# A gated linear attention layer with experts: gate sums by a scan on VectorE, second norm on ScalarE, new order of the work

**Profile.** How to read it: one execution, slowest core, us unless ns; L and a number is a source line. 1 busy time by engine, 2 the same in 40 slices (tenths; PEclk the granted TensorE clock), 3 DMA queues, 4 the chain that set the end, 5 groups by cost and what they waited for, 6 DMA issues and landing times. The chain is left out here.

```text
span 266.4 us, 6021 instructions
## 1 busy us (share of the span) xinstructions
PE 255.4 (96%) x1984; PEld 238.1 (89%) x1984; DVE 189.4 (71%) x458; ACT 176.6 (66%) x366; POOL 114.0 (43%) x136
## 2 busy tenths in 40 slices
PE   6799999999999999999999999899999999999994
PEld 6697888989979989889889798899999999999994
DVE  4667777787787778877876968456766667676653
ACT  3477666775975885686768731487777788778741
POOL 4332343163261461331411432276766767676500
PEclk9799999999999999999999999999999999999999
DMA  4795742101102102001001001594758494750211
GB/s 126 127 372 195 182 198 43 42 0 42 43 1 46 38 13 56 15 0 42 0 2 39 0 2 41 171 361 144 252 170 319 174 329 170 249 201 0 80 42 39
DMA packets 11674, 29.08 MB, mean 109 GB/s; under 512 B 1408, under 2 KB 6272, under 8 KB 11648
## 3 DMA queue, kind: packets, MB, share of 16 engines
q1 hardware_dynamic: 10880, 26.51, 29.1%
q0 software_dynamic: 768, 2.23, 4.8%
HBM read 24.54 MB, written 4.19 MB: 108 GB/s over the span
## 5 line engine op out<-in xcount | busy, mean ns | idle before, releaser
L496 POOL TENSOR_TENSOR e_lo<-raw,e_hi 128x512 fp32r<-128x512 f32 (+1 forms) x42 | 54.7, 1310 | 28.8 <-ACT e_hi L507 28.7
L1049 PE MATMUL bank<-x_hi,e_hi 128*128 128x256 f32 x176 | 49.4, 281 | 0.0
L1051 PE MATMUL bank<-x_hi,e_lo 128*128 128x256 f32 x176 | 49.2, 280 | 0.0
L1050 PE MATMUL bank<-x_lo,e_hi 128*128 128x256 f32 x176 | 49.2, 280 | 0.0
L507 ACT ACTIVATE e_hi<-raw 128x512 fp32r<-128x512 f32 (+2 forms) x96 | 47.3, 499 | 0.1
L1014 DVE TENSOR_TENSOR bank<-am,bank 128x256 f32<-128x256 f32 (+1 forms) x48 | 20.6, 430 | 25.9 <-ACT am L685 24.0
L507 ACT ACTIVATE o_hi<-bank 128x256 fp32r<-128x256 f32 (+1 forms) x64 | 28.1, 439 | 13.0 <-PE bank L1131 7.8
L1049 PEld LDWEIGHTS bank<-x_hi,e_hi 128*128 128x128 f32 x176 | 33.4, 190 | 0.0
L1050 PEld LDWEIGHTS bank<-x_lo,e_hi 128*128 128x128 f32 x176 | 33.1, 188 | 0.0
L1051 PEld LDWEIGHTS bank<-x_hi,e_lo 128*128 128x128 f32 x176 | 33.1, 188 | 0.0
L685 ACT ACTIVATE am<-bank 128x256 f32<-128x256 f32 (+1 forms) x48 | 18.3, 381 | 19.7 <-PE bank L1051 18.9
(11 more groups left out here) (126 smaller groups left out, 685.8 us busy)
## 6 DMA issues: line engine op xcount, KB each, us to landing
raw<-w SPq DMA_DIRECT2D x16, 768.0 KB, 5.2
raw<-w SPq DMA_DIRECT2D x8, 640.0 KB, 4.9
scratch<-Hres SPq DMA_DIRECT2D x16, 128.0 KB
sg<-scratch SPq DMA_DIRECT2D x8, 256.0 KB, 4.5
out<-v_sb SPq DMA_DIRECT2D x7, 256.0 KB, 3.9
raw<-w_attn SPq DMA_DIRECT2D x2, 512.0 KB, 5.8
raw<-w_attn SPq DMA_DIRECT2D x1, 528.0 KB, 4.4
raw<-w_o SPq DMA_DIRECT2D x1, 512.0 KB, 4.2
```

The costliest lines, as they stand in the source:

```text
L496: nc.gpsimd.tensor_tensor(e_lo[:, a:a + n], raw[1 - s][:, a:a + n], e_hi[:, a:a + n].bitcast(f32), ALU.subtract).then_inc(w13_lo_done, 1)
L1049: mm(out, wh, xh, start=k == 0, stop=False)
L1050: mm(out, wh, xl, start=False, stop=False)
L1051: last = mm(out, wl, xh, start=False, stop=k == n - 1)
```

**Old kernel.**

| | before |
|---|---|
| median time, 3 runs | 267.8 us (267.78 to 267.98) |
| the profiled execution, its own time | 268.16 us |
| its span in the profile | 266.4 us |
| PE busy | 255.4 us (96%) |
| DVE busy | 189.4 us (71%) |
| ACT busy | 176.6 us (66%) |
| POOL busy | 114.0 us (43%) |
| mean granted PE clock | 0.992 |

**Computes.**

```python
h = base_weight.T[x] + lora_A[x] @ lora_B
xn = layernorm(h)
q, k, v = xn @ Wq, xn @ Wk, xn @ Wv
gk = log_sigmoid(xn @ gk_w1 @ gk_w2 + gk_b2) / 16
b = cumsum(gk)                      # within each chunk of 64 tokens
# per chunk, with the state H carried on:
qg, kg = q * exp(b) * scale, k * exp(-b)
o = qg @ H + (qg @ kg.T * causal) @ v
o = o / rms(o) * g_norm_w * silu(xn @ Wg)
h = h + o @ Wo
x2 = layernorm(h)
y = h + (silu(x2 @ w1[e]) * (x2 @ w3[e])) @ w2[e]   # e: the token's expert
```

**Change tried.** The gate matmul now gives its result with the channels on the partitions and the tokens in the free dimension. The running sums are formed on VectorE by one `tensor_tensor_scan` over 520 elements, with a factor of 0 where a chunk begins, instead of by four fp32 matmuls against `cum_w`. So that both chunks can be summed outward from the middle, the host reverses the first 64 tokens of each sequence and puts the experts in the same order; the results are turned back. ScalarE forms both exponentials from the sums in SBUF. The second norm is scaled by ScalarE (with a shift that GpSimd computes) into `xn2`, and the residual sum goes to a new tensor `h2`. GpSimd does the low part of `w2` of the first expert in place of VectorE. TensorE issues the gate matmul and both value groups ahead of q and k from step 2 on. The last pair has other PSUM banks, one of the three runs of `keep_warm` in the drain is dropped and one is shorter by one, the opening and the drain are reordered.

```diff
         a_ps = [bank[4], bank[5]]
-        z_ps = cum_ps = bank[4]
...
-        g_ps = [bank[7], bank[6]]
+        g_ps = [bank[7], bank[4]]
...
-            return bank[t] if late(j) else g_ps[t]
+            if late(j):
+                return bank[6 - t]
+
+            return bank[2] if opened(j) and t else g_ps[t]
+
+        def o_bank(j, t):
+            return bank[t] if late(j) else o_ps[t]
+
+        def v_bank(j, t):
+            return bank[7] if late(j) and t else v_ps
...
+            pool.wait_ge(consts, 8)
+            nc.gpsimd.memset(keep[:, :].rearrange("p (b h n) -> p (b h) n", h=2, n=CHUNK + 1)[:, :, 0:1], 0.0).then_inc(consts, 1)
...
+                cols = first2(c)
+                pool.wait_ge(w2_hi_done, c + 1)
+                nc.gpsimd.tensor_tensor(e_lo[:, cols], raw[0][:, cols], e_hi[:, cols].bitcast(f32),
+                                        ALU.subtract).then_inc(w2_lo_done, 1)
+
+            def second_shift(j, rstd2_ready, count):
+                pool.wait_ge(minus_mean2_done, j + 1)
+                pool.wait_ge(rstd2_ready, count)
+                nc.gpsimd.tensor_tensor(shift2[:, :], minus_mean2[:, :], rstd2[:, :], ALU.mult).then_inc(shift2_done, 1)
+
+            def second_minus_mean(j):
+                nc.gpsimd.tensor_scalar(minus_mean2[:, :], mv2[:, :, 0], -1.0, 0.0, ALU.mult, ALU.add).then_inc(minus_mean2_done, 1)
 
             def second_rstd(j):
                 need(pool, rstd2_done, j)
+                need(pool, shift2_done, j)
                 wait_apart(pool, mv2_done, j + 1, pool_passed)
                 nc.gpsimd.tensor_scalar(veps2[:, :], mv2[:, :, 1], 1.0, EPS, ALU.mult, ALU.add).then_inc(veps2_done, 1)
+                second_minus_mean(j)
                 pool.wait_ge(veps2_done, j + 1)
                 need(pool, xn2_done, j)
                 nc.gpsimd.tensor_tensor(rstd2[:, :], veps2[:, :], minus_half[:, 0:2], ALU.pow).then_inc(rstd2_done, 1)
+                second_shift(j, rstd2_done, j + 1)
...
+            def second_normed(j):
+                act.wait_ge(shift2_done, j + 1)
+                need(act, xt2_done, j)
+                for t in range(2):
+                    last = nc.scalar.activation(xn2[:, t, :], h2[:, t, :], ACT.Identity, bias=shift2[:, t:t + 1],
+                                                scale=rstd2[:, t:t + 1])
+                last.then_inc(xn2_done, 1)
...
+            def split_high(i):
...
+                copy(e_hi[:, first13(c)], raw[0][:, first13(c)]).then_inc(w13_hi_done, 1)
+                cols = first2(c)
+                copy(e_hi[:, cols], raw[0][:, cols]).then_inc(w2_hi_done, 1)
...
+            def decays(j):
+                act.wait_ge(scan_done, j + 1)
+                need(act, qg_done, j)
+                need(act, kg_done, j)
+                sums = gk[:, :].rearrange("p (b h n) -> p b h n", h=2, n=CHUNK + 1)[:, :, :, 0:CHUNK]
+                factors = e_qk[:, :, :, :].rearrange("p (b h) w n -> p b (h w) n", h=2)
+                nc.scalar.activation(factors[:, :, 1:3, :], sums, ACT.Exp, scale=1.0 / GATE_NORM).then_inc(epos_done, 1)
+                nc.scalar.activation(factors[:, :, 0::3, :], sums, ACT.Exp, scale=-1.0 / GATE_NORM).then_inc(eneg_done, 1)
...
+                log_sigmoid(fw)
+                if opened(fw):
+                    v_copy(fw, 0)
+                    decays(fw)
+                    v_copy(fw, 1)
+                    x_high(en)
+                    table_set(TABLE_SILU)
+                    silu(fw, 0)
+                    silu(fw, 1)
+                    return
+                square(bk, 0)
+                if on(cc):
+                    second_normed(cc)
+                if late(fw):
+                    decays(fw)
+                    table_set(TABLE_SILU)
+                    square(bk, 1)
+                    v_copy(fw, 0)
...
+                square(bk, 1)
...
-                    square(bk, 0)
+                    split_high(i)
+                decays(fw)
+                v_copy(fw, 0)
+                table_set(TABLE_SILU)
+                silu(fw, 0)
                 if on(cc):
                     x2_high(cc)
-                if on(fw) and not late(fw):
-                    log_sigmoid(fw)
-                if on(bk):
-                    square(bk, 1)
-                if on(fw):
-                    v_copy(fw, 0)
-                if on(bk) and not late(fw):
-                    o_high(bk, 0)
-                if on(fw):
-                    j = fw
-                    act.wait_ge(cum_done, j + 1)
-                    need(act, qg_done, j)
-                    nc.scalar.activation(e_pos[:, :, :].rearrange("p k n -> p (k n)"), cum_ps[:, :], ACT.Exp).then_inc(epos_done, 1)
-                    need(act, kg_done, j)
-                    nc.scalar.activation(e_neg[:, :, :].rearrange("p k n -> p (k n)"), cum_ps[:, :], ACT.Exp, scale=-1.0).then_inc(eneg_done, 1)
-                if late(fw):
-                    v_copy(fw, 1)
-                    o_high(bk, 0)
-                    table_set(TABLE_SILU)
-                else:
-                    table_set(TABLE_SILU)
-                    silu(fw, 0)
-                    v_copy(fw, 1)
-                    silu(fw, 1)
-                    if on(bk):
-                        o_high(bk, 1)
+                v_copy(fw, 1)
+                o_high(bk, 0)
+                silu(fw, 1)
+                o_high(bk, 1)
...
-            o_high(M, 1)
             square(L, 0)
+            o_high(M, 0)
             square(L, 1)
             silu(L, 0)
             silu(L, 1)
+            o_high(M, 1)
+            table_set(TABLE_LN_EXP)
             o_high(L, 0)
             o_high(L, 1)
+            act.wait_ge(mv2_done, NP - 1)
+            act.wait_ge(rstd2_done, NP - 2)
+            nc.scalar.activation(veps2[:, :], mv2[:, :, 1], ACT.Ln, bias=eps_sb[:, 0:1]).then_inc(closing["log2"], 1)
+            act.wait_ge(closing["log2"], 1)
+            act.wait_ge(shift2_done, NP - 2)
+            nc.scalar.activation(rstd2[:, :], veps2[:, :], ACT.Exp, scale=-0.5).then_inc(closing["rstd2"], 1)
+            second_normed(M)
...
-                need(dve, cum_done, j)
-                nc.vector.scalar_tensor_tensor(gk[:, :, :].rearrange("p a b -> p (a b)"), z_ps[:, :], 0.0,
-                                               lsig[:, :], ALU.min, ALU.subtract).then_inc(gk_done, 1)
+                need(dve, eneg_done, j)
+                nc.vector.scalar_tensor_tensor(gk[:, :].rearrange("p (b n) -> p b n", n=SCAN)[:, :, 1:1 + S],
+                                               z_ps[:, :].rearrange("p (b n) -> p b n", n=S), 0.0,
+                                               lsig[:, :].rearrange("p (b n) -> p b n", n=S),
+                                               ALU.min, ALU.subtract).then_inc(gk_done, 1)
+
+            def running_sums(j):
+
+                dve.wait_ge(consts, 9)
+                wait_apart(dve, gk_done, j + 1, dve_passed)
+                nc.vector.tensor_tensor_scan(gk[:, :], keep[:, :], gk[:, :], 0.0, ALU.mult, ALU.add).then_inc(scan_done, 1)
...
 
             def second_residual(j):
                 dve.wait_ge(wo_done, j + 1)
...
-                nc.vector.tensor_tensor(rows, rows, wo_ps[:, :].rearrange("p (t d) -> p t d", t=2), ALU.add).then_inc(h2_done, 1)
+                need(dve, h2_stored, 2 * 16 * j)
+                need(dve, xn2_done, j)
+                nc.vector.tensor_tensor(h2[:, :, :], Hres[:, bass.ds(2 * j, 2), 0:D],
+                                        wo_ps[:, :].rearrange("p (t d) -> p t d", t=2), ALU.add).then_inc(h2_done, 1)
 
             def second_norm(j):
...
+                if on(i - 3):
+                    x2_low(i - 3)
                 if on(bk):
                     mask_scores(bk)
+                parts = rank_parts(i)
+                dve.wait_ge(lrx_hi_done, i + 2)
+                nc.vector.tensor_tensor(lr_x[2 * BLK:2 * BLK + RANK, parts, :], lr_ps[0:RANK, parts, :],
+                                        lr_x[0:RANK, parts, :].bitcast(f32), ALU.subtract).then_inc(lrx_lo_done, 1)
+                if opened(fw):
+                    wa_low(2, slice(WQKG, WCOLS))
+                    wa_low(3, slice(WQK, WQKG))
+                    first_residual(en)
+                    first_stats(en)
+                    log_sigmoid(fw)
+                    first_aggr(en)
+                    running_sums(fw)
+                    first_normed(en)
+                    gated_qk(fw)
+                    return
                 if on(cc):
                     second_residual(cc)
                     second_norm(cc)
...
+                if isinstance(i, int) and i == 1:
+                    split_wo()
+                log_sigmoid(fw)
                 if late(fw):
-                    log_sigmoid(fw)
-                if on(bk):
+                    running_sums(fw)
                     sums(bk, 0)
-                if on(cc):
-                    x2_low(cc)
-                if late(fw):
```

(247 more changed lines are left out.)

186 lines of the change are left out of this document (70 added, 116 removed).

**Forecast.** The prediction took TensorE to bound the kernel between 20 and 165 us: 267.8 - 7.0 (running sums) - 0.6 (value groups) + 0.5 (waits), with 0.2 for the drain, comes to 260.5 us, range 257.8 to 264.0.

**Outcome.**

| | before | after |
|---|---|---|
| median time, 20 runs each | 268.01 us (267.58 to 269.29) | 269.14 us (268.81 to 269.74) |
| the profiled execution, its own time | 268.16 us | 269.49 us |
| its span | 266.4 us | 267.8 us |
| PE busy | 255.4 us | 247.0 us |
| DVE / ACT / POOL busy | 189.4 / 176.6 / 114.0 us | 196.9 / 186.7 / 123.8 us |

A forecast was written before the change was run, and what follows sets the result against it.

The forecast's parts named there:

- What leaves TensorE: TensorE's queue, eight pairs: four fp32 running-sum matmuls per pair go, 6.5 to 9.5 us, taken as 7.0; value groups save 0.6.
- joined value groups: On TensorE, joining the two value groups saves one fp32 exit per pair, about 0.08 us, 0.6 us in all.
- What is added lies beside TensorE: VectorE stays at about 14.9 us, ScalarE near 14, against a step of about 17.5; both fit.
- 0.5 us left for waits: Waits on TensorE, likely since VectorE's and ScalarE's in-order queues are 80 to 85% full; 0.5 us added to the sum.
- The opening, counted as nothing: The reordered opening of the kernel: no gain or loss counted.
- The drain, counted as a gain of 0.2 us: Last pair's own banks and the reordered drain return a little of the short waits there, 0.2 us.
- The way to a slower kernel: Gate matmul, logarithm, scan, exponentials, products too late for next scores: 1.3 us in each of eight pairs, 270.9 us; slower 0.07.

**Why the prediction was wrong.**

The measured change is +1.1 us (268.01 to 269.14); forecast was a gain of about 7 us, 260.5 us within 257.8 to 264.0.

**The main cause of the measured outcome.** In five of the eight steps VectorE's scalings into `xn`, the output of the first norm, run beside two subtractions on GpSimd and take 2.12 instead of 0.74 us. `o_lo`, the low part of the attention output, stands behind them and comes late; until it is formed, the PSUM bank in which TensorE begins the next step is not free. TensorE stands idle for 1.2 us in each of the five steps, 6.1 us in all, which eats the 0.85 us that each step saves and more. With GpSimd's subtractions held back until the scalings were done, and nothing else changed, the kernel took 264.1 us, 5.0 us less. With the scalings left slow and only `o_lo` taken ahead of the products `qg` and `kg` on VectorE it took 264.7 us. So the loss needs both: scalings 1.4 us longer, and a queue in which the result that TensorE wants stands behind them and the products.

**How the two engines disturb each other.** The first slow scaling ended 0.14 us after GpSimd's first subtraction, which had begun before it (79.38 against 79.24 us). It goes the other way round too: beside the scan, whose two inputs lie in SBUF and which had begun first, GpSimd's small `ms` took 0.95 us instead of 0.19 and ended with it. The Trainium skill, "SBUF — State Buffer", section "SBUF: two separate sides", says that VectorE and GpSimd share one pair of SBUF ports as an exclusive lock, which VectorE needs in its 2-port modes or for two SBUF inputs and which the operation that starts first keeps to its end. The trace agrees in both cases.

**What leaves TensorE: right, a little high.** The forecast took 7.0 us for the running sums and 0.6 for joined value groups, 0.95 us a pair. TensorE's busy time in a steady step fell by 0.85 us, from 18.33 to 17.48 us, and once the wait was out of the way the step fell from about 18.6 to 17.8 us.

**"What is added lies beside TensorE", with 0.5 us left for waits: wrong, and this is the step that failed.** The forecast summed VectorE's work to 14.9 us in a step of 17.5, found that it fits, and put 0.5 us for waits into the sum. The waits of TensorE for `o_lo` alone are 6.1 us; all its waits between 20 and 165 us are 10.1 us, against 2.2 before. Two things were missing. The first is a cost: VectorE was busy for 15.97 us. The scan, taken as 0.7 to 1.35 us, measured 1.23; but the scalings cost 1.4 us more beside GpSimd, for which the forecast had no term. It summed durations of rows, and here the duration of a row depended on what GpSimd did beside it. With GpSimd's subtractions held back VectorE's work was 14.7 us. The second is the order: the forecast looked at how full the queues are and not at what stands last in them. With `o_lo` alone moved forward VectorE stayed at 15.96 us and the kernel still took 4.4 us less, so a full queue by itself was not the limit. The diff shows `o_lo` placed behind the products, and the bank it holds is the one in which the next step begins.

**The opening, counted as nothing: wrong, in step 1.** In the profiled executions step 1 went from 15.95 to 18.31 us. A wait of 1.77 us for the copy of the first `v` and a stretch at half clock behind it look like the cause. But with the copy put ahead of the exponentials the kernel took 269.1 us, the same as without: step 1 took 17.68 us, and TensorE waited 1.7 us for `o_lo` at its end, since VectorE's queue gave it no sooner. The same 17.67 to 17.68 us stand in three variants that leave the copy where it was and ran at full clock there, so the half clock makes 0.6 us of the 18.31. With `o_lo` ahead of the products in step 1 as well, the copy moved and GpSimd held back, step 1 took 16.6 us and the whole 263.05 us. One thing more was added to this step: VectorE's three operations that split `wo` (2.6 us) begin at 31.21 us in it, where the kernel before had begun them at 25.54 us. What they cost there no run shows.

**The drain, counted as a gain of 0.2 us: too little.** Step 7 and the drain lost 2.08 us, of which about 0.85 are the running sums of the last pair (an estimate, from the busy time that a steady step lost). Where the rest comes from was not traced. Without it the result would be about 3 us slower and not 1.1.

**The way to a slower kernel was named, with the wrong carrier.** The forecast named the chain from gate matmul to scan and products as possibly too late for the next scores, by 1.3 us a step. It was in time: TensorE waited for `kg` once, 0.5 us, as it had before. The 1.2 us a step came from `o_lo`. A change of 0.4% counts as "the same" within 2%, to which the forecast gave 0.03; with the 0.07 for "slower" that is 0.10 for no gain at all, too little for a change that reorders all four queues.

What stays open: the best kernel measured is 2.5 us above the 260.5 us of the forecast; about 0.3 us in each of four steps are waits of the transposes for `o_lo`, which by then waits for ScalarE's `o_hi`, 0.6 us lie in step 1, and the rest was not traced.

**What to carry to other kernels.**

When work is taken off the engine that bounds a kernel, look in every in-order queue for the instruction that this engine needs first in the next step: its place can count for more than the queue's sum of work (moving one `o_lo` forward, ahead of 1.2 us of other work, was worth 4.4 us here). Before a GpSimd operation is placed behind a small one that also releases VectorE, ask whether VectorE's next operation works from SBUF alone: if it does, the two meet in every step, as they did here. And a wait that ends last need not be the cause: taking away a wait of 1.8 us gained nothing, since another engine's queue ended the step at the same moment.

**What the runs showed of the hardware.**

- A scaling of 256 fp32 elements from SBUF to SBUF on VectorE takes 0.40 us alone and 1.37 us beside a subtraction of 512 elements on GpSimd that began 0.06 us before it. Operations on VectorE with an input in PSUM kept their time: `og` (1.13 us for four) and `qg` and `kg` (0.68 us each) beside the subtraction of 512 elements, `o_lo` (0.69 us) beside the one of 256.
- It goes both ways. Beside VectorE's scan, 72.99 to 74.22 us, GpSimd's scaling of 4 elements took until 74.21 (timelines of the kernel after, VectorE and GpSimd; the second `ms` has no scan beside it). In one variant `shift`, an operation on 2 elements, took 1.19 us beside the scan, instead of 0.20:

```profile
72.99 1.23 DVE L887 TENSOR_TENSOR_SCAN gk<-keep,gk 128x520 f32<-128x520 f32 x1
...
73.26 0.95 POOL L485 TENSOR_SCALAR ms<-ss 128x4 f32<-128x4 f32 x1 [0.40 <-issue]
...
75.64 0.19 POOL L485 TENSOR_SCALAR ms<-ss 128x4 f32<-128x4 f32 x1 [0.33 <-issue]
```

- The scan of 520 elements took 1.23 us, where elementwise operations on 512 with one input in PSUM took 0.68.
- In the profiled execution after, TensorE stood idle from 37.5 to 39.2 us, and from 41 to 43 us it was granted 0.50 of the clock, the lower of its two levels (1.2 GHz) (windows view of the kernel after, us, PE busy, PEclk):

```profile
37.50:39.20 1.70, 0.00 (x0) 1.00 1.02 425
39.20:41.00 1.80, 1.77 (x6) 0.69 0.90 378
41.00:42.00 1.00, 1.00 (x5) 0.50 0.03 12
42.00:43.00 1.00, 1.00 (x5) 0.50 0.00 0
```

  The kernel before shows 0.50 from 10 to 12 us instead. The idle stretch alone does not bring it: with GpSimd's subtractions held back TensorE waited 1.8 us at the same place, and the granted clock of that step was 1.00.
